# Graph layers on one core: where the neighbour means, the perceptron's inputs and the degree sums are held and computed

### What is the reference?

```python
h = relu(layernorm(x))                                   # 3125 x 64
msg = h[src] + edge_attr                                 # 103125 x 64
mean = segment_sum(msg, dst) / maximum(deg, 1)[:, None]
h = (1 + eps) * h + mean
h = relu(batchnorm(h @ W1 + b1))                         # 64 -> 128
x = x + relu(batchnorm(h @ W2 + b2))                     # 128 -> 64
h = relu(layernorm(x))
dinv = where(deg > 0, rsqrt(deg), 0)                     # deg: edges by source node
# three Chebyshev layers with 6 terms each on h, with the edge weight -dinv[row] * dinv[col]
x = x + cheb(cheb(cheb(h)))
```

### What was edited?

The means of a tile no longer go to DRAM and back: VectorE writes them into an SBUF tile, at first in the part of C that the last tile will fill (`early`), and ScalarE copies these over once, ahead of the last tile. The loads of h, eps, W1 (twice, for both halves of the partitions), W2 and the vectors are issued at the end of the counting stage, behind the last tile's features. The 625 degree matmuls are split into three parts: 6 tiles at the end of the counting stage, 6 behind the first linear layer, 13 behind the last turn of the perceptron; the small operations on the degrees move into the Chebyshev stage. The first linear layer reads two tiles stacked on 128 partitions, with one matmul of 64 rows for each half. The matmuls for `omega` come behind the second linear layer. The turned result has three PSUM banks in place of four. Some matmuls of the first Chebyshev round stand between the chunks of its input.

```diff
+    run(c_at + (G - 1) * s.NP * 2, top, [("early", T, (G - 1) * D, F32)])
+    agg_at = run(c_at - G * D * 4, c_at, [("agg", T, G * D, F32)]) - G * D * 4
...
+    run(vecs, zed, [("hTq", P, (G + 1) // 2 * T, F32)])
+    fx0_at = c_at - 2 * FN * D * 4
+    hin_at = max(zed, fx0_at)
+    after_h = run(hin_at, fx0_at + FN * D * 4, [("hin", T, G * D, F32)])
+    run(hin_at, after_h, [("vabs", D, 3 * K * D, F32)])
+    small = run(after_h, fx0_at + FN * D * 4, [
+        ("W1t", P, s.H, F32), ("W2t", s.H, D, F32), ("vec", P, 6, F32), ("ep1", T, 2, F32)])
...
-def stage_features(nc, s, b, act, i, odd, q):
-
-    act.wait_ge(q.agg_stored, 16 * i + 16)
+def stage_features(nc, s, b, act, i, odd, q, joined):
+
+    if joined is not None:
+        act.wait_ge(q.sums_joined, joined)
     stage = (b.stagef0, b.stagef1)[odd]
     nc.scalar.activation(stage[:, :], b.ps[0:T, FEATS * BANK:FEATS * BANK + s.D], ACT.Copy).then_inc(q.feats_staged, 1)
...
-def mean_of(nc, s, b, dve, i, odd, q):
+def mean_of(nc, s, b, dve, i, odd, q, to):
...
-    nc.vector.tensor_scalar(stage[:, :], stage[:, :], b.rdeg[:, 1:2], None, ALU.mult).then_inc(q.sums_joined, 1)
...
-def store_mean(nc, s, b, act, i, odd, q):
-
-    act.wait_ge(q.sums_joined, i + 2)
-    stage = (b.stagef0, b.stagef1)[odd]
-    act.dma_start(b.agg_dram[:, ds(i * s.D, s.D)], stage[:, :]).then_inc(q.agg_stored, 16)
+    nc.vector.tensor_scalar(to[:, ds(i * s.D, s.D)], stage[:, :], b.rdeg[:, 1:2], None, ALU.mult).then_inc(q.sums_joined, 1)
...
+def degrees(nc, s, b, tiles):
+
+    for i in tiles:
+        for k in range(s.G):
+            at = i * s.NP + k * T
+            last = nc.tensor.matmul(b.ps[:, DEG * BANK + k:DEG * BANK + k + 1], b.C[:, at:at + P], b.ones16[0:T, 0:1],
+                                    start=(i == 0 and k == 0), stop=(i == s.G - 1 and k == s.G - 1),
+                                    skip_group_check=True)
+    return last
...
+def load_perceptron(nc, s, b, A, sp, w):
+
+    sp.dma_start(b.ep1[:, 0:1], A.eps.unsqueeze(0).broadcast_to([T, 1])).then_inc(w.eps_in, 16)
+    sp.dma_start(b.hin[:, :], b.h_dram).then_inc(w.h_in, 16)
+    for half in range(2):
+        sp.dma_start(b.W1t[half * s.D:(half + 1) * s.D, :], A.W1).then_inc(w.weights_in, 16)
+    vectors = ((A.b1, s.H), (A.gamma1, s.H), (A.beta1, s.H), (A.b2, s.D), (A.gamma2, s.D), (A.beta2, s.D))
+    for n, (v, rows) in enumerate(vectors):
+        sp.dma_start(b.vec[0:rows, n:n + 1], v.unsqueeze(1)).then_inc(w.weights_in, 16)
+    sp.dma_start(b.W2t[:, :], A.W2).then_inc(w.weights_in, 16)
...
         by_pairs(sp, load)
+        sp.wait_ge(q.feats_used, G + 2)
+        load_perceptron(nc, s, b, A, sp, w)
...
-                    mean_of(nc, s, b, dve, i - 2, odd, q)
+                    mean_of(nc, s, b, dve, i - 2, odd, q, b.agg if isinstance(i, int) else b.early)
...
             sum_and_turn(nc, s, b, pe, G - 1, n, q)
+        degrees(nc, s, b, range(FIRST_DEGREES))
...
+        def move_early():
+
+            act.wait_ge(q.sums_joined, G - 2)
+            act.wait_ge(q.feats_used, G + 1)
+            nc.scalar.activation(b.agg[:, 0:(G - 3) * D], b.early[:, 0:(G - 3) * D], ACT.Copy).then_inc(q.early_moved, 1)
+            act.wait_ge(q.early_moved, 1)
+
+        def next_tile(j, odd, joined=None, last=False):
+            if last:
+                move_early()
...
                 if g == 1:
-                    stage_features(nc, s, b, act, j, odd, q)
-                if g == 4 and not first:
-                    store_mean(nc, s, b, act, j - 1, 1 - odd, q)
+                    stage_features(nc, s, b, act, j, odd, q, joined)
             stage_sums(nc, s, b, act, j, q)
 
...
-        stage_features(nc, s, b, act, G - 1, 0, q)
...
+        stage_features(nc, s, b, act, G - 1, 0, q, G - 1)
...
             store_turned(nc, s, b, act, G - 1, n, q)
         stage_sums(nc, s, b, act, G - 1, q)
-        store_mean(nc, s, b, act, G - 2, 1, q)
-        store_mean(nc, s, b, act, G - 1, 0, q)
-        act.wait_ge(q.agg_stored, 16 * G + 32)
...
         def _(sp):
-            sp.dma_start(b.agg[:, :], b.agg_dram).then_inc(agg_in, 16)
-            sp.dma_start(b.hc[:, :], b.h_dram).then_inc(h_in, 16)
...
-            pool.wait_ge(deg_max, 1)
-            nc.gpsimd.partition_all_reduce(b.growth[:, :], b.growth[:, :], T,
-                                           RMAX).then_inc(deg_allmax, 1)
...
-            pe.wait_ge(ones_set, 1)
-            pe.wait_ge(eps_in, 16)
-            nc.tensor.matmul(ps[0:T, 7 * BANK + G:7 * BANK + G + 1], b.onesf[0:1, 0:T], b.ep1[0:1, 0:1], start=True,
...
-            for n in range(NCH):
-                degrees(n)
...
-                nc.tensor.matmul(ps[:, (2 + n % 2) * BANK:(2 + n % 2) * BANK + kn * T], b.W1t[:, :],
-                                 b.hT[:, k0 * T:(k0 + kn) * T], start=True, stop=True).then_inc(z1_made, 1)
+                for o in range(min(kn, 2)):
+                    at, w_o = (4 + 2 * (n % 2) + o) * BANK, (kn - o + 1) // 2 * T
+                    rows = slice(o * D, (o + 1) * D)
+                    last = nc.tensor.matmul(ps[:, at:at + w_o], b.W1t[rows, :],
+                                            b.hTq[rows, k0 // 2 * T:k0 // 2 * T + w_o], start=True, stop=True)
+                last.then_inc(z1_made, 1)
...
+            degrees(nc, s, b, range(FIRST_DEGREES, FIRST_DEGREES + 6))
+            for n, (k0, kn) in enumerate(s.chunks):
+                pe.wait_ge(a1_made, n + 1)
+                if n >= 2:
+                    pe.wait_ge(z2_copied, n - 1)
+                nc.tensor.matmul(ps[0:D, (4 + n % 2) * BANK:(4 + n % 2) * BANK + kn * T], b.W2t[:, :],
+                                 b.z1[:, k0 * T:(k0 + kn) * T], start=True, stop=True).then_inc(z2_made, 1)
             pe.wait_ge(abs_made, 1)
+            pe.wait_ge(ones_set, 1)
             for layer in range(3):
                 last = nc.tensor.matmul(ps[0:T, omega_banks[layer] * BANK:omega_banks[layer] * BANK + K * D], b.onesf[0:D, 0:T],
                                         b.vabs[:, layer * K * D:(layer + 1) * K * D], start=True, stop=True)
             last.then_inc(omega_summed, 1)
             for n, (k0, kn) in enumerate(s.chunks):
-                pe.wait_ge(a1_made, n + 1)
...
-                if n == 0:
+                if n == TURNS - 1:
                     pe.wait_ge(omega_made, 1)
-                if n >= 4:
-                    pe.wait_ge(a2_used, n - 3)
+                if n >= TURNS:
+                    pe.wait_ge(a2_used, n - TURNS + 1)
                 for k in range(kn):
-                    at = (n % 4) * BANK + k * D
+                    at = (n % TURNS) * BANK + k * D
                     last = nc.tensor.matmul(ps[0:T, at:at + D], b.hT[:, (k0 + k) * T:(k0 + k + 1) * T],
                                             b.identf[0:D, 0:D], start=True, stop=True)
                 last.then_inc(a2_turned, 1)
+            degrees(nc, s, b, range(FIRST_DEGREES + 6, G)).then_inc(d.deg_made, 1)
 
...
-                nc.scalar.activation(b.z1[:, k0 * T:(k0 + kn) * T], ps[:, at:at + kn * T], ACT.Identity,
+                if n == 0:
+                    act.wait_ge(hcat_made, NCH)
+                at, o, half = (4 + 2 * (n % 2)) * BANK, min(kn, 2), (kn + 1) // 2
+                z = ps[:, at:at + 2 * BANK].rearrange("p (o c) -> p o c", c=BANK)[:, 0:o, 0:half * T]
+                nc.scalar.activation(b.z1[:, k0 * T:(k0 + kn) * T].rearrange("p (k o t) -> p o k t", o=o, t=T),
+                                     z.rearrange("p o (k t) -> p o k t", t=T), ACT.Identity,
...
-                copy_turned_rows(nc, s, b, b.hT, (n % 2) * BANK, k0, kn).then_inc(h_copied, 1)
+                rows, w_n, at = min(kn, 2) * D, (kn + 1) // 2 * T, (n % 2) * BANK
+                nc.scalar.activation(b.hTq[0:rows, k0 // 2 * T:k0 // 2 * T + w_n], ps[0:rows, at:at + w_n],
+                                     ACT.Copy).then_inc(h_copied, 1)
...
-            act.wait_ge(deg_safe, 1)
-            nc.scalar.activation(b.stc[:, G:2 * G], b.stc[:, 0:G], ACT.Sqrt).then_inc(deg_root, 1)
...
-            act.wait_ge(deg_allmax, 1)
-
-            nc.scalar.activation(b.growth[:, :], b.growth[:, :], ACT.Sqrt, scale=4.0).then_inc(growth_made, 1)
...
-            dve.wait_ge(eps_wide, 1)
-            link(nc.vector.tensor_scalar(b.ep1[:, 1:2], ps[0:T, 7 * BANK + G:7 * BANK + G + 1], 1.0, None, ALU.add))
-            dve.sem_inc(eps_used, 1)
-
+            dve.wait_ge(eps_in, 16)
+            link(nc.vector.tensor_scalar(b.ep1[:, 1:2], b.ep1[:, 0:1], 1.0, None, ALU.add))
             dve.wait_ge(h_in, 16)
-            dve.wait_ge(agg_in, 16)
             for k0, kn in s.chunks:
-                hj = b.hc[:, k0 * D:(k0 + kn) * D]
-                nc.vector.scalar_tensor_tensor(hj, hj, b.ep1[:, 1:2], b.agg[:, k0 * D:(k0 + kn) * D], ALU.mult,
+                at = slice(k0 * D, (k0 + kn) * D)
+                nc.vector.scalar_tensor_tensor(b.hc[:, at], b.hin[:, at], b.ep1[:, 1:2], b.agg[:, at], ALU.mult,
...
```

(119 more changed lines are left out.)

24 lines of the change are left out of this document (6 added, 18 removed).

### What does the profiler show before the change?

How to read it: one execution, slowest core, us unless ns; L and a number is a source line. 1 busy time by engine, 2 the same in 40 slices (tenths; PEclk the granted TensorE clock), 3 DMA queues, 4 the chain that set the end, 5 groups by cost and what they waited for, 6 DMA issues and landing times.

```text
span 990.3 us, 24783 instructions
## 1 busy us (share of the span) xinstructions
PE 868.0 (88%) x9002; PEld 549.0 (55%) x9002; DVE 686.6 (69%) x1594; ACT 303.8 (31%) x704; POOL 81.7 (8%) x162
## 2 busy tenths in 40 slices
PE   2248888888886975899999999999999999999997
PEld 1137777777776625554545555545545555455454
DVE  4869999999992246456756757667668566576664
ACT  0436767676763262211111122111111221111111
POOL 3511212121202000000000000000000000000000
PEclk9999999999997565699999999999999999999999
DMA  7245545454542110000000000000000000000001
GB/s 226 78 144 157 163 140 174 131 179 136 167 121 51 54 32 1 1 1 1 1 1 1 1 2 1 1 1 1 1 1 2 1 1 1 1 2 1 1 4 29
DMA packets 37317, 49.67 MB, mean 50 GB/s; under 512 B 19103, under 2 KB 23491, under 8 KB 37255
## 3 DMA queue, kind: packets, MB, share of 16 engines
q1 hardware_dynamic: 26322, 42.95, 13.6%
q0 software_dynamic: 4224, 1.90, 1.6%
q10 hardware_dynamic: 6708, 3.97, 1.4%
HBM read 42.21 MB, written 6.59 MB: 49 GB/s over the span
## 4 chain that ended last, share of the span: by engine, by line
PE 58%; DVE 1%; ACT 1%; issue 1%
PE ps L1302 49%; PE ps L1285 4%; PE ps L1320 3%; PE ps L945 1%; DVE sum L1485 1%; ACT other L1414 0%; ACT hN L1401 0%; ACT bB L1401 0%; DVE ua L1545 0%; DVE ua L1523 0%; DVE hc L1548 0%
## 5 line engine op out<-in xcount | busy, mean ns | idle before, releaser
L1302 PE MATMUL ps<-C,vs 125*128 125x500 f16 (+1 forms) x2625 | 515.4, 352 | 0.0
L1302 PEld LDWEIGHTS ps<-C,vs 125*128 125x128 f16 x2625 | 240.7, 98 | 239.6 <-issue 2.1
L1414 ACT ACTIVATE other<-ps 64x250 f32<-64x250 f32 (+1 forms) x195 | 71.5, 367 | 436.2 <-PE ps L1302 435.1
L629 DVE TENSOR_TENSOR hot<-digits,iotas 128x2560 f16<-128x2560 f16 x125 | 185.1, 1483 | 14.4 <-PE ps L696 8.6
L1485 DVE TENSOR_TENSOR sum<-ps,other 64x250 f32<-64x250 f32 (+1 forms) x195 | 79.1, 405 | 132.9 <-ACT other L1414 130.9
L696 PE MATMUL ps<-hot 128*128 128x125 f16 x1250 | 95.7, 222 | 32.3 <-DVE hot L629 31.2
L743 ACT ACTIVATE C<-ps 125x625 f32 (+1 forms) x125 | 89.8, 719 | 70.3 <-PE ps L696 67.2
L696 PEld LDWEIGHTS ps<-hot 128*128 128x128 f16 x1250 | 76.6, 99 | 44.4 <-ACT C L743 23.6
L506 ACT ACTIVATE C<-ps 125x500 f32 (+3 forms) x175 | 88.4, 539 | 13.2 <-PE ps L485 13.2
L479 PE MATMUL ps<-hs,C 125*128 125x129 f16 x625 | 70.4, 222 | 16.1 <-ACT stageh L513 15.6
L572 POOL DMA_DIRECT2D dk<-in_dst_dram x100 | 54.7, 548 | 172.0 <-issue 172.0
(11 more groups left out here) (178 smaller groups left out, 661.6 us busy)
## 6 DMA issues: line engine op xcount, KB each, us to landing
fx<-in_edge_attr_dram SPq DMA_DIRECT2D x50, 352.0 KB, 3.6
fx<-in_edge_attr_dram SPq DMA_DIRECT2D x25, 384.0 KB, 3.9
fx<-in_edge_attr_dram SPq DMA_DIRECT2D x25, 320.0 KB, 3.5
key_dram<-keyf SPq DMA_DIRECT2D x4, 512.0 KB, 9.0
key_dram<-keyf ACTq DMA_DIRECT2D x4, 512.0 KB, 7.9
dk<-in_dst_dram POOLq DMA_DIRECT2D x50, 5.5 KB, 3.3
xa<-in_x_dram SPq DMA_DIRECT2D x1, 781.2 KB
h_dram<-xca SPq DMA_DIRECT2D x1, 781.2 KB
```

Source lines behind the costliest of these rows:

```text
L629: return nc.vector.tensor_tensor(nc_to, digit.unsqueeze(3).broadcast_to([P, blocks, 2, P, HALF]), both_iotas.unsqueeze(1).broadcast_to([P, ...
L1302: last = nc.tensor.matmul(ps[:, at:at + kn * T], source[:, k * 2 * D:(k + 1) * 2 * D], b.C[:, k * s.NP + k0 * T:k * s.NP + (k0 + kn) * T], ...
L1414: last = nc.scalar.activation(other[n % 2][to_row:to_row + D, 0:w], ps[row:row + D, at + k * T:at + k * T + w], ACT.Copy)
```

### What were the times without the change?

| what | value |
|---|---|
| device time, median of 3 (lowest to highest) | 994.66 us (993.51 to 994.88) |
| the profiled execution: time, and its span in the trace | 992.13 us, 990.3 us |
| TensorE matmuls busy, share of the span | 868.0 us, 88% |
| VectorE busy | 686.6 us, 69% |
| ScalarE busy | 303.8 us, 31% |
| Chebyshev matmuls with C (L1302) busy | 515.4 us in 2625 instructions |

### Did it help?

The changed kernel takes 964.15 us (median of 4 runs, 958.76 to 967.14) against 994.09 us before (993.23 to 994.88). The ratio is 0.97, with a 95% interval of 0.9664 to 0.9735.

A forecast was written before the change was run, and what follows sets the result against it. It took DMA to bound the stage border, then TensorE once the loads moved early. Terms -19 - 6 + 2 + 2 + 0.5 - 3 + 1 = -22.5, with some 3 us from an earlier clock: -25, or 969 us, range 961 to 979.

The forecast's parts named there:

- The start of the sum: Sum of means and h behind the stage border: start near 314.5 us in place of 333.56, saving 19 us.
- TensorE's 150 degree matmuls: Ahead of the stage border: said to take 4.1 us, end near 313.5 and set the start of the sum.
- The first linear layer: Bound by TensorE at 2.03 us per chunk; two halves side by side about 1.1, saving 6 us over 7 chunks.
- the second linear layer: Omega matmuls make room for 4.1 us of degrees; the layer may run longer at the lower clock, plus 2 us.
- The last 325 degree matmuls: After the final turn of the perceptron: 9 us long, ending about 2 us behind the layer norm, plus 2 us.
- The start of the Chebyshev stage: Degree arithmetic adds 0.5 us, filled waits save 3, an earlier clock may save some 3 more.
- filled waits: Chebyshev start: interleaved matmuls fill four of TensorE's 0.76 us waits per chunk for ScalarE, saving 3 us.
- the earlier clock: Chebyshev start: denser work may lift the clock earlier, saving some 3 us more.
- ScalarE's copy of the early means: In the counting stage: said to cost about 1 us.

### Why the sum came out near, and which steps missed

The kernel became 29.9 us faster in the medians (994.09 to 964.15) and 27.2 us in the two profiled spans; forecast were some 25 us, to 969. The main cause is that h and the weights are loaded while the counting stage ends, so that the sum of means and h no longer waits for them behind the stage border. With these loads alone put back behind the stage border, the sum of means and h started at 332.47 us, 14.2 us later than in the changed kernel (318.27), and the kernel took 977.02 us in place of 964.15. The early start also needs the means in SBUF: before, their reload stood on the same queue behind the border, as large as that of h (781 KB), and half the bytes of the two had landed only by 324.9 us. What the early load would earn without the kept means no run shows.

1. **The start of the sum, forecast 19 us earlier, came 15.3 us earlier.** This step missed. It had TensorE's 150 degree matmuls end near 313.5 and the sum start 1 us behind them. Their length was right (4.1 us forecast, 3.9 measured). It had been scaled from matmuls at granted clock 0.50, while these ran mostly at 1.00, but their length hardly depends on it: 26 ns each here, 27 ns each in the last 325 at 0.50. They ended at 314.15, 0.6 us later than forecast, and the sum started 4.1 us behind them in place of 1. Of these 4.1 us, 3.9 pass before any engine starts behind the border. The forecast had no term for them: they are the way out of the branch around the counting stage, which has one path for inputs in order and one for any input: with the branch and the code of its second path left out, the next block started 0.25 us behind TensorE's last matmul. Which of the two, the jump or the length of the code, makes the cost was not separated. The kernel before had the same 4.0 us, from 309.17 to 313.17, beside the store of the last mean; the forecast put the whole stretch down to DMA. With the store gone and the degree matmuls moved behind the border it was still 3.95 us (309.17 to 313.12), so the store did not set the border. The Trainium skill, "Runtime: NRT & Kernel Launch", section "Instruction fetch mechanics", says that a taken branch whose target lies outside the window of code at hand waits until a DMA has fetched it. The traces agree with a wait of this kind: with the branch, one 16 KB packet on an instruction queue starts 0.4 to 0.9 us behind TensorE's last matmul in every profiled kernel; without it the next one on that queue starts 10.8 us behind that matmul. The packet takes 0.9 to 1.4 us, so it does not fill the 3.9 us, and the traces do not say for which engine it is.

2. **Keeping the means in SBUF earned little by itself at the border.** With h loaded behind the border and the means kept in SBUF, the wait from the border to the sum was 15.4 us; in the kernel before, with both loaded there, it was 20.4 (313.17 to 333.56). Of the 5 us won, 3.9 went to the later border, which the 150 degree matmuls ahead of it moved from 313.17 to 317.10 in that run. The sum then started only 1.1 us earlier than in the kernel before.

3. **The first linear layer, forecast 6 us, gave 5.3.** Chunks came 3.10 us apart before and 2.28 after, both at granted clock 0.50. With the layer unpacked alone they were 3.11 apart again and the kernel took 971.88 us, 7.7 more. "TensorEngine Tiling (Array Packing)", a page of the Trainium skill, says under "Key Properties" that different tiles of the array work independently and can load weights and multiply in parallel. The trace agrees: four matmuls of 250 columns on two halves of 64 rows took 1.21 us where two of 500 columns on one half took 2.03.

4. **The matmuls for `omega` (sums of the absolute Chebyshev weights) and the second linear layer, forecast 2 us worse, came 0.6 better** (12.95 to 12.38 us from the first to the second ReLU). This step missed. The degrees took the place of the omega matmuls as expected, but the clock rose in the course of the layer, and its mean over the stretch was 0.81, against 0.76 before. Where it was 0.66, with the branch left out and with the first layer unpacked, the stretch took 14.4 to 14.5 us, 1.5 more than before: the forecast's plus 2 is near to what it costs when the clock rises later.

5. **The last 325 degree matmuls, forecast 2 us, add 1.1 ahead of the border to the Chebyshev stage:** it now follows the layer norm's last instruction (368.86) by 1.6 us, where before it followed by 0.5. The stretch from the second ReLU on, with the layer norm, got 1.6 us shorter, which was not forecast, and the two together make 0.5 us less. The 1.6 us are gone by the third addition of the turned result, which ends 6.6 us into the stretch before and 5.0 after. TensorE turns that result, and over the first 2.6 us its granted clock was 0.50 before and 1.00 after; no run tried this cause alone.

6. **The start of the Chebyshev stage, forecast 5.5 us better, got 5.4 better** (29.46 to 24.09 us). With the round's matmuls alone put back behind the input it took 29.66 us. So the new order is the cause. It goes with both effects that the forecast named, filled waits and the earlier clock: a turn that has the round's matmuls before it waits for nothing, where others wait 0.76 us, and the granted clock of the stretch is 0.76 with the interleaved order and 0.64 without. How the 5.4 us divide between the two no run shows.

7. **ScalarE's copy of the early means, forecast to cost 1 us, cost nothing that the trace shows.** It took 1.40 us, and the features of the last two tiles were 9.64 us apart both before and after. The counting stage did end 1.2 us later in the profiled execution, but its end differs by up to 3 us from one profiled kernel to the next with the same work in it; why was not tried.

So the forecast had the main mechanism, and missed 3.7 us at the start of the sum. The second linear layer and the layer norm, forecast as 4 us worse together and measured as 1.1 better, gave 5.1 us that more than made that good. That the total came so near is in this part luck.

### What carries over to other kernels?

When a load is taken off a stage border, ask what ends second there, and read the idle gap behind that engine's last instruction as well: here it was 3.9 us for leaving a branch, which the profile of before did not show as a wait of its own. Work that used to fill a wait for nothing (here the 625 degree matmuls under a 20 us load) has to go somewhere once the wait is gone, and is paid in full ahead of a border. Judge a change of 5 us by its own stretch of the trace, since the place where the clock rises moved the whole by 4.3 us between two executions of one program.

### What did the runs show of the hardware that had not been expected?

- From TensorE's last matmul of the counting stage to the first instruction behind the border it took 3.8 to 4.0 us in all seven profiled executions with the branch (with the loads late or early, with the degrees ahead of the border or behind it), and 0.25 us without the branch and its second path.
- The degree matmuls, of one column each, took nearly the same at both levels of the clock: 150 took 3.91 us with the granted clock at 1.00 for the first 3.5 us, which is 26 ns each, and 325 took 8.89 us at 0.50, which is 27 ns each.
- TensorE's clock fell to its lower level (granted 0.50, 1.2 GHz) at 313.7 us in the changed kernel, while the degree matmuls ran and before the gap at the border. From there it rose inside the first linear layer in one execution of the changed kernel, 4.7 us after the sum's start, and not until the second linear layer in another, 22.8 us after it, with the same instructions: 13.63 against 17.97 us for the stretch. Of the four timed runs the shortest, 958.76 us, had the highest mean clock, 0.976; that it rose there in the same place was not seen. "TensorE: Matmul & The Clock Gate", Part 1, in the Trainium skill says that the half rate is the resting state, that activity releases it, and that the moment varies from run to run. The two executions agree, with 18 us between the two moments.
- The load of h, 781 KB, landed 15.4 us after its issue when it was issued behind the border, beside the filters and weights, and 11.2 us after it when it was issued at the end of the counting stage and the degree matmuls stood behind the border. In that order the sum waited for this load again, 1.3 us.
